# An edge stage by node tile, with the node update and the router inside its loop

## The diff under test

The edge stage now goes by tile of 128 destination nodes. A tile's window is 34 chunks (4352 edges) from its first edge on, worked in four groups of 9, 9, 8 and 8 chunks. The source and destination numbers of a window come as 34 rows of 128 each (512 bytes), are cast by ScalarE and turned by one TensorE transpose. The transposed one-hot is made by ScalarE from the destinations, which a DMA spreads over all partitions, in bf16; the destination scores are split into three bf16 parts for the look-up. Edges beyond a tile's window go through `overflow`, a plain loop of quads of steps before the stage. The node update and the router of tiles t-1 and t-2 run inside the loop of tile t, `last_tiles` does what is left, and the expert weights are loaded there. Stage 1 also finds each tile's first edge and writes padded copies of the edge lists.

```diff
+WCH = 34
+WIN = WCH * P
+GROUPS = (9, 9, 8, 8)
+SPLIT = 3
...
-                stage2(nc, table, schedule, zeroed, src_sc, dst_tab, tile_lo, tile_n, counts, seg_max)
-                bounds(nc, table, schedule, ident, node_iota, neg_first, dst_tab, srcT, dstT, counts, seg_max)
-                stage3(nc, table, schedule, acc, ident, node_iota, neg_first, dst_tab, srcT, dstT, counts)
...
-            stage4(nc, gamma, beta, gate_w, gate_b, gw, gb, gate_in, w1, w1_sb, w1_in, x_all, acc, mean_var, rstd, nmr, norms)
...
-        route(nc, gw, gb, gate_in, w2, w2_sb, w2_in, dispatched, x_all, ident, rstd, nmr, slots, gates, taken)
+                        overflow(nc, table, schedule, src_pad, dst_pad, acc, ident, node_iota, neg_first, dst_tab, counts)
+                stage3(nc, table, src_pad, dst_pad, dst_half, dispatched, finish, node_iota, node_id, neg_main, dst_split,
+                       lo_i)
...
+        last_tiles(nc, finish, finish.base, taken, dispatched, w1, w2, w1_sb, w2_sb, w1_in, w2_in)
...
 # stage3, SyncE
+            def edges(t, head):
...
+                for i, v in enumerate((src_pad, dst_pad)):
+                    sp.dma_start(edges_i[i * WCH:(i + 1) * WCH, :],
+                                 v[bass.ds(lo, WIN)].rearrange("(r e) -> r e", e=P)).then_inc(edges_in, 16)
...
+                sp.dma_start(dst_row[:, :], dst_half[bass.ds(lo, WIN)].unsqueeze(0).to_broadcast([P, WIN])).then_inc(row_in, 16)
...
 # stage3, GpSimd
+            def tile(t, head, old, last=False):
+                for g in range(NG):
+                    pool.wait_ge(idx_ready, t * NG + g + 1)
...
+                        pool.wait_ge(msg_ready, (t - 1) * NG + g + 1)
...
+                    for k in range(GROUPS[g]):
+                        pool.indirect_dma_start(gat[:, GSTART[g] + k, :], None, table,
+                                                bass.IndirectOffsetOnAxis(ap=idx[g][:, k:k + 1], axis=0)).then_inc(landed[g], 16)
+                    if g == 0 and old >= 3:
+                        finish.send(pool, t - 3, dispatched, pool_turn)
...
 # stage3, ScalarE
+            def rows(t, head):
+                act.wait_ge(row_in, t * 16 + 16)
+                if not head:
+                    act.wait_ge(look_done, t * NG)
+                act.activation(hotT[:, :], dst_row[:, :], ACT.Abs, bias=neg_id[:, bass.ds(t, 1)]).then_inc(apart_ready, 1)
+                act.wait_ge(apart_ready, t + 1)
+                act.activation(hotT[:, :], hotT[:, :], ACT.Relu, bias=1.0, scale=-1.0).then_inc(hotT_ready, 1)
...
+            def tile(t, head, old, last=False):
+                if not last:
+                    cast(t + 1, False)
+                if old >= 1:
+                    finish.norm_inner(act, t - 1)
+                    finish.root_inner(act, t - 1)
+                    if old >= 2:
+                        finish.root_outer(act, t - 2)
+                    act.preload_act_table(ACT.Exp)
+                for g in range(NG):
+                    m, n = g % 2, GROUPS[g]
+                    if g == 1 and old >= 1:
+                        finish.centre(act, t - 1)
+                    if g == 1 and old >= 2:
+                        finish.norm_outer(act, t - 2)
+                        finish.turned(act, t - 2, ps_t)
+                    if g == 2 and old >= 1:
+                        finish.lower(act, t - 1)
+                    if g == 2 and old >= 2:
+                        finish.odds(act, t - 2)
+                    if g == NG - 1 and not last:
+                        rows(t + 1, False)
+                    act.wait_ge(score_ready, t * NG + g + 1)
+                    if not (head and g < 2):
+                        act.wait_ge(sum_done, t * NG + (g - 1))
+                    act.activation(weight[:, m, 0:n, :], score[:, m, 0:n, :], ACT.Exp).then_inc(weight_ready, 1)
+                    act.activation(msg[:, m, 0:n, D:SUM], score[:, m, 0:n, :], ACT.Exp).then_inc(denom_ready, 1)
+                    if not last:
+                        sources(t + 1, g, False)
+                if not last:
+                    relative(t + 1, False)
...
 # stage3, TensorE
+            def tile(t, head, old, last=False):
+                if not last:
+                    edges_up(t + 1, False)
+                for g in range(NG):
+                    if g < NG - 1:
+                        look(t, g + 1, head)
+                    elif not last:
+                        look(t + 1, 0, False)
+                    if g == 1 and old >= 2:
+                        finish.vote(pe, t - 2, ps_route)
+                    total(t, g, head)
+                    if g == 0 and old >= 2:
+                        finish.turn(pe, t - 2, ps_t)
+                    if g == 1 and old >= 2:
+                        finish.ranks(pe, t - 2, ps_route)
...
 # stage3, VectorE
+            def group(t, g, head):
...
+                dve.wait_ge(look_done, t * NG + g + 1)
+                dve.tensor_reduce(looked[:, 0:n, :], ps_look[m][:, 0:n * SPLIT * 2 * HEADS].rearrange(
+                    "p (j c h) -> p j h c", c=SPLIT, h=2 * HEADS), AX.X, ALU.add).then_inc(look_read, 1)
+                dve.wait_ge(landed[g], (t + 1) * (16 * n))
...
+                dve.tensor_tensor(both[:, 0:n, :], gat[:, j:j + n, D:ROW], looked[:, 0:n, :], ALU.add).then_inc(both_ready, 1)
...
+                dve.tensor_reduce(score[:, m, 0:n, :], both[:, 0:n, :].rearrange("p j (c h) -> p j h c", h=HEADS),
+                                  AX.X, ALU.max).then_inc(score_ready, 1)
...
+                dve.tensor_tensor(hot[:, m, 0:n, :], iota.unsqueeze(1).to_broadcast([P, n, P]),
+                                  rel[:, j:j + n].unsqueeze(2).to_broadcast([P, n, P]), ALU.is_equal).then_inc(hot_ready, 1)
+                dve.wait_ge(weight_ready, t * NG + g + 1)
+                dve.tensor_tensor(msg[:, m, 0:n, 0:D].rearrange("p j (h d) -> p j h d", d=HD),
+                                  gat[:, j:j + n, 0:D].rearrange("p j (h d) -> p j h d", d=HD),
+                                  weight[:, m, 0:n, :].unsqueeze(3).to_broadcast([P, n, HEADS, HD]),
                                   ALU.mult).then_inc(msg_ready, 1)
...
+            def tile(t, head, old, last=False):
+                if old >= 1:
+                    finish.sums(dve, link, t - 1, ps_sum)
+                for g in range(NG):
+                    group(t, g, head)
+                    if g == 0 and old >= 1:
+                        finish.scale_inner(dve, link, t - 1)
+                    if g == 0 and old >= 2:
+                        finish.scale_outer(dve, link, t - 2)
+                    if g == 1 and old >= 1:
+                        finish.lift(dve, link, t - 1)
+                    if g == 1 and old >= 2:
+                        finish.choose(dve, link, t - 2, ps_route)
+                    if g == 2 and old >= 1:
+                        finish.join(dve, link, t - 1)
+                    if g == 2 and old >= 2:
+                        finish.place(dve, link, t - 2, ps_route)
...
 # Finish: the node update and the router of one tile
+    def sums(self, dve, link, a, ps_sum):
...
+        dve.wait_ge(self.sum_done, a * NG + NG)
+        dve.tensor_tensor(self.num[:, :], one(self.acc[:, bass.ds(a, 1), :]), ps_sum[:, 0:SUM], ALU.add).then_inc(self.added, 1)
...
+        dve.tensor_scalar(self.var1[:, :], self.mv1[:, 1:2], EPS, None, ALU.add).then_inc(self.var1_ready, 1)
...
+    def root_inner(self, act, a):
+        act.wait_ge(self.var1_ready, a + 1)
+        act.activation(self.std1[:, :], self.var1[:, :], ACT.Sqrt).then_inc(self.std1_ready, 1)
```

More of the change, by code:

```diff
@@ L444, in _ @@
                 last.then_inc(wa_done, 1)
[L445 to L451, removed]
+            pe.wait_ge(consts, 10)
+            pe.wait_ge(cuts_ready, 1)
+            for b in range(CB):
+                pe.matmul(ps_r[0:TILES, 0:P], cut[:, b, :], dst_f[:, b, :], start=(b == 0), stop=(b == CB - 1))
+            for b in range(CB):
+                pe.matmul(ps_r[0:TILES, P:P + 1], cut[:, b, :], ones[:, 0:1], start=(b == 0), stop=(b == CB - 1))
+            for b in range(CB):
+                last = pe.matmul(ps_r[0:TILES, P + 1:P + 2], whole[:, b, :], ones[:, 0:1], start=(b == 0), stop=(b == CB - 1))
+            last.then_inc(rows_found, 1)
             pe.wait_ge(wext_ready, 2)
@@ new lines, in step @@
+                def step(it, k):
+                    n = it * QUAD + k + 1
+                    tile = each.tile(dve, it, k)
+                    link(dve.tensor_scalar(rel[:, :], each.dst_i[:, k:k + 1], neg_first[:, bass.ds(tile, 1)], None, ALU.add))
+                    dve.tensor_tensor(hot[:, :], node_iota[:, :], rel[:, 0:1].to_broadcast([P, P]),
+                                      ALU.is_equal).then_inc(hot_ready, 1)
+                    dve.wait_ge(hot_tr, n)
+                    link(dve.tensor_scalar(away[:, :], ps_hot[:, 0:P], -1.0, FAR, ALU.add, ALU.mult))
+                    dve.wait_ge(landed[k], it * 16 + 16)
```

(260 more changed lines are left out.)

1169 lines of the change are left out of this document (541 added, 628 removed).

## What the kernel has to compute

```python
x0 = layernorm(x)
hh = (x0 @ W).reshape(n, 8, 32)
scores = leaky_relu(s_src[src] + s_dst[dst], 0.2)         # s_* = hh times a_*
e = exp(scores - segment_max(scores, dst)[dst])
alpha = e / segment_sum(e, dst)[dst]
out = segment_sum(hh[src] * alpha[:, :, None], dst).reshape(n, 256)
x = x + elu(layernorm(out + x0) * gamma + beta)           # node update
y = layernorm(x)
top2 of y @ gate_w + gate_b; softmax of the two           # router
x = x + layernorm(y + sum_of_two(w * (relu(y @ w1 + b1) @ w2 + b2))) * fgamma + fbeta
```

## Baseline

| what | value |
|---|---|
| timed runs, median | 3395.32 us |
| timed runs, lowest to highest | 3358.76 to 3401.78 us |
| span of the profiled execution | 3974.2 us |
| mean granted TensorE clock in it | 0.712 of full speed |
| busy share PE / DVE / ACT / POOL | 67% / 49% / 29% / 49% |
| instructions | 63681 |

### Its profile

The page is one execution under the profiler, slowest core; times in us unless marked ns, Lnnn a source line. Parts: engine busy times, 40 slices in busy tenths (PEclk is TensorE's granted clock), DMA queues, the critical chain, the costliest instruction groups (busy, mean ns, idle before and its releaser), DMA issues. The chain is left out here.

```text
span 3974.2 us, 63681 instructions
## 1 busy us (share of the span) xinstructions
PE 2665.6 (67%) x11030; PEld 2067.8 (52%) x11031; DVE 1943.5 (49%) x5747; ACT 1154.1 (29%) x4391; POOL 1958.4 (49%) x1920
## 2 busy tenths in 40 slices
PE   5377777777777777776777677777740444999900
PEld 4356556566556655555556555555530442666600
DVE  6355555555545554555545555555569322222246
ACT  4222222222222222222222222222244221333333
POOL 1255565655555665565656556656645451000065
PEclk8676776766777776677777767667765556999955
DMA  4333333333333333333333333333340323333333
GB/s 128 92 82 86 83 85 85 87 84 85 83 83 85 85 87 81 84 84 84 86 84 85 84 83 86 86 81 84 86 129 0 122 74 94 97 96 96 96 99 102
DMA packets 199124, 348.04 MB, mean 88 GB/s; under 512 B 56146, under 2 KB 134976, under 8 KB 199092
## 3 DMA queue, kind: packets, MB, share of 16 engines
q0 software_dynamic: 90432, 259.73, 23.8%
q1 hardware_dynamic: 99636, 87.69, 7.2%
q10 hardware_dynamic: 9024, 0.30, 0.1%
HBM read 301.28 MB, written 46.28 MB: 87 GB/s over the span
## 5 line engine op out<-in xcount | busy, mean ns | idle before, releaser
L849 POOL DMA_INDIRECT gat<-table,idx x1680 | 1663.8, 990 | 1130.7 <-ACT idx L886 638.4
L954 PE MATMUL ps_sum<-msg,hot 128*128 128x264 f32 x3348 | 1363.3, 546 | 0.0
L945 PE MATMUL ps_hot<-ident,hot 128*128 128x128 f32 x1680 | 463.7, 370 | 756.3 <-DVE hot L987 668.6
L954 PEld LDWEIGHTS ps_sum<-msg,hot 128*128 128x128 f32 x3348 | 809.5, 267 | 117.1
L945 PEld LDWEIGHTS ps_hot<-ident,hot 128*128 128x128 f32 x1680 | 266.8, 186 | 1073.3 <-DVE hot L987 676.6
L1002 DVE TENSOR_TENSOR acc<-acc,ps_sum 128x264 f32 x836 | 357.3, 427 | 787.7 <-PE ps_sum L954 446.9
L935 PEld LDWEIGHTS ps_look<-dst_tab,hotT 128*128 128x128 f32 x3356 | 644.7, 268 | 4.7 <-issue 1.3
L935 PE MATMUL ps_look<-dst_tab,hotT 128*128 x3356 | 605.8, 298 | 0.9 <-ACT hotT L905 0.9
L905 ACT ACTIVATE hotT<-ps_hot 128x256 f32<-128x256 f32 x840 | 322.6, 384 | 950.0 <-remote 401.2
L1005 DVE TENSOR_TENSOR msg<-gat,msg 128x512 f32<-128x512 f32 x838 | 577.3, 689 | 17.3 <-ACT msg L900 14.9
L900 ACT ACTIVATE msg<-score 128x16 f32<-128x16 f32 x838 | 180.9, 216 | 1088.7 <-DVE score L993 735.6
(11 more groups left out here) (270 smaller groups left out, 1687.0 us busy)
## 6 DMA issues: line engine op xcount, KB each, us to landing
gat<-table,idx POOLq DMA_INDIRECT x1680
w_sb<-in_L_ffn_w_dram SPq DMA_DIRECT2D x8, 2048.0 KB, 16.5
xt<-dispatched SPq DMA_DIRECT2D x111, 128.0 KB, 2.1
b_t<-in_L_ffn_b_dram SPq DMA_DIRECT2D x109, 128.0 KB, 3.0
expert_out<-o_sb SPq DMA_DIRECT2D x105, 128.0 KB, 1.7
table<-rows SPq DMA_DIRECT2D x49, 128.0 KB, 1.7
x_all<-in_x_dram SPq DMA_DIRECT2D x6, 896.0 KB, 10.3
out_dram<-normed SPq DMA_DIRECT2D x6, 896.0 KB, 4.3
```

The lines of the kernel that those rows point to most:

```text
L849: pool.indirect_dma_start(gat[:, k, j, :], None, table, bass.IndirectOffsetOnAxis(ap=idx[:, k, j:j + 1], axis=0)).then_inc(landed[k], 16)
L945: last = pe.transpose(ps_hot[k % 2][:, j * P:(j + 1) * P], hot[:, k, j, :], ident[:, :])
L954: last = pe.matmul(ps_sum[(k - SUMS) % 2][:, 0:SUM], hot[:, (k - SUMS) % BODY, j, :], msg[:, (k - SUMS) % MSGS, j, :], start=(j == 0), sto ...
```

## On the chip

Faster: a run takes 6.7% less time than it did.

The changed kernel takes 3150.38 us (3148.43 to 3151.33, four runs) against 3389.87 us (3358.76 to 3401.78, four runs) of the kernel before in the same comparison: a ratio of 0.933 with a 95% interval of 0.927 to 0.939, or 240 us less. Its profiled execution has a span of 3149.6 us, the same as its timed runs.

A forecast was written before the change was run, and what follows sets the result against it. The edge stage's round of short, mutually waiting instructions was taken as the bound. Savings of 380 + 300 - 85 = 595 us of 3974.2, 15%, applied to the timed 3395 us, gave about 2890 us, between 2660 and 3100.

The forecast's parts named there:

- GpSimd becomes the floor: Edge stage after the change: 34 gathers and two scatters take about 46 us a tile, 49 x 46 = 2254 us.
- a round of short, mutually waiting instructions: Edge stage before the change: this sets its 2781 us, 3.31 us per step of two chunks, with no engine full.
- 380 us off the stage: Edge stage: four large groups of chunks a tile bring it to 49 us a tile, 2400 us in all, 380 less.
- Shares of the long span: Whole kernel: a gain of 595 of the profiled 3974.2 us, 15%, applied to the timed 3395 us, gives about 2890.
- The floor after the change: Edge stage: GpSimd's gathers at 990 ns plus 0.27 us of issue, with two scatters, 46 us a tile, 2254 us.
- The 3 us a tile: Tile's end: VectorE waits for the last sums and ScalarE for the deviation; a tile is put at 49 us.
- The stages that left: Node update and router as separate stages: 339 us go, last tiles put back some 40, so 300 us gained.
- The preparation: Work with padded copies and the overflow loop: adds an estimated 85 us.
- The strongest way to the other side: Edge stage: without overlap a tile takes 75 us, the stage 3675 and the kernel about 3980; slower had chance 0.04.

## Afterwards

### Why the prediction was wrong

The forecast was 2890 us (2660 to 3100); measured were 3150 us. The direction was right and the gain was under half of what was forecast, 240 us instead of 500.

The main cause of the gain is that the node update and the router no longer run as stages of their own behind the edge stage: 300 us fell away there, of which their two scatters a tile cost 125 again in the edge stage. With the router in it the edge stage itself did not get shorter, 2222 us against 2193: GpSimd's gathers (indirect DMAs that fetch the rows of 128 edges each), one every 1.25 to 1.3 us, set it before the change and after it. The parts by the traces, in us, with those of before from an execution of that kernel with its edge stage run twice (the stage halved), and in the last column those of the changed kernel with node update and router put back behind the edge stage:

| part | before | changed | changed, node update and router apart |
|---|---|---|---|
| up to the first gather | 160 | 214 | 213 |
| edge stage | 2193 | 2222 | 2097 |
| from the last sum to the experts | 383 | 83 | 379 |
| experts and the end | 631 | 631 | 630 |
| sum | 3367 | 3150 | 3319 |

The sum falls by 217 us: 300 gained behind the edge stage, 54 lost ahead of it, 29 lost in it. The 240 us of the timed runs are 23 more, which is within the spread of those of the kernel before (3359 to 3402 us). With node update and router out of the loop again the kernel took 3320 us, so their move is worth 170 us, and the new edge stage alone 58 us against the 3378 of the kernel before measured beside it. The table has 48 of these 58: 96 us from shorter and fewer gathers and 5 behind them, less 53 of preparation.

**"GpSimd becomes the floor": the step that failed.** The prediction held that no engine was full in the edge stage of before and that a round of short, mutually waiting instructions set its 2781 us, since GpSimd waited 638 us for indices in the profile; from this it took 380 us off the stage, where the parts above show 29 more. That profiled execution did not run like the timed ones: 3974 us against 3390. With the edge stage run twice the kernel took 5570 us, so one edge stage takes 2192 us in timed runs, and the trace of it shows 3135 of 3360 gathers following each other at once. With half the gathers left out, the kernel before fell to 2749 us. GpSimd was the floor already, and larger groups, a look-up in bf16 and fewer transposes take no gather away. Why the one profiled execution was slower in this stage stays open: its mean granted clock was 0.712 against 0.78 to 0.81, and a sum took TensorE 546 ns in the mean against 470 in the trace with the stage twice, which would fit a slower round that held GpSimd up there, but no run changed the clock.

**Shares of the long span.** The prediction knew that the profiled span is 580 us longer than the timed runs and spread this over all stages: it took its gain of 595 of 3974 us as 15% and subtracted that from 3395. By the two traces it lay in one stage: 2781 us there against 2193. The stage that the change was thought to shorten held nearly all of it. Its own sum held a warning: scaled in this way, its 2400 us of edge stage become some 2050 us in timed runs, less than the 2254 us that it had put as the floor of gathers and scatters; they would have had to run faster than in the profile.

**The floor after the change: right, in part by luck.** GpSimd's time for the 34 gathers and two scatters of a tile was put at 46 us, 2254 in all; a tile of the changed kernel took 45.35 and the stage 2222. A gather was put at 990 ns with 0.27 us behind it, and took 948 with 0.30: two errors that nearly cancel. The 3 us a tile that the prediction put on top, 49 us in all, for waits at the tile's end, did not come: a tile's 34 chunks have a buffer each, and after the start no wait of GpSimd is longer than 0.3 us. The next limit is close, though: with 18 gathers a tile instead of 34 the kernel took 2957 us, 41.1 us a tile.

**The stages that left: right.** Node update and router as stages of their own were to give 300 us, and behind the edge stage 300 fell away. But the router's two scatters a tile, counted in the forecast's 46 us, stand in the queue that is full, and out of the loop again they give the edge stage back 125 us. The preparation, put at 85 us, cost 54.

**What was not seen.** Two operands of VectorE, the exponents and the row of node numbers, lie in PSUM in the changed kernel. With these two in SBUF, so that the one-hot and the message product read SBUF alone, it took 3479 us, slower than the kernel before: a gather that starts beside a product then ends only after it, and the mean is 1148 ns instead of 948. Without this placement the change would have lost time. The page "SBUF — State Buffer" of the Trainium skill, section "Who interferes with whom", says that a VectorE instruction with two SBUF inputs contends with a GpSimd instruction that reads SBUF, and that one with a single SBUF input, outside the two-port modes, does not. The trace agrees for gathers, whose row numbers lie in SBUF: one took 3.08 us beside a product from SBUF and 0.95 us beside one with an operand in PSUM. The same section infers that such a product leaves the making of DMA descriptors alone; these gathers, held for up to 3.08 us, were not left alone.

The strongest way to the other side, in which a tile's steps do not overlap and it takes 75 us, did not come near: a tile took 45.35 us.

### What to carry to other kernels

Compare the span of a profiled execution with the timed runs before reading a bottleneck from it; when it is longer, by 17% here, one can price the stage in timed runs by running it twice. Look first at how many instructions of the fullest kind there are and at how closely they can follow each other: here 1680 gathers at 1.30 us are 2184 of 2193 us. When indirect DMAs from GpSimd are the floor, try one input of the long VectorE instructions beside them in PSUM (329 us here), and count what every other scatter in that queue costs (1.3 us each here).

### What the runs showed of the hardware

- An indirect DMA of 128 rows of 1088 bytes holds GpSimd for 0.945 us and the next follows 0.30 us later where VectorE's one-hot and message product have one operand in PSUM: 942 to 962 ns over 1666 gathers of the changed kernel with node update and router behind the edge stage. The data land 2.8 us (median) after issue there. "Perfetto Trace Analysis" of the Trainium skill, section "DMA Instruction — SWDGE (GPSIMD)", says that such an instruction's profiled end is that of descriptor generation and not of the data, and the 0.95 us against 2.8 us agree with it.
- VectorE's message product hardly gets longer when it holds a gather up: 2418 ns in the mean with both inputs in SBUF and 2411 ns with one in PSUM. The length of VectorE's rows gives no hint of the loss; it shows in GpSimd's, 1148 against 948 ns.
- With half the gathers left out, the edge stage of the kernel before ran at a granted clock of 0.99, nearly all of it at the upper of TensorE's two clock levels (2.4 GHz), with TensorE 92% busy; with that stage twice, where TensorE was busy 80 to 82%, stretches of a millisecond show 0.84 to 0.87, a mix of both levels; in the slower profiled execution it was busy 74% at 0.71.
